# Eight slots for loaded weight tiles instead of ten, six slots for split tiles instead of five, in an eight-core transformer block

## The chip, the cores and the metric

One Trainium2 chip, all 8 cores. Every core runs the same program on its own two batches (128 tokens) and reads all weights. The metric is the device time in microseconds (us) of the slowest core; the number shown is the median of several runs.

## The reference, cut to what matters

```python
x = x + _L0_xattn_ref(_layernorm(x), ctx_512, Wq, Wkv_expand, Wout)   # 16 heads of 64, causal, q @ k / 8
x = x + _L0_attn_ref(_layernorm(x), Wq, bq, Wk, bk, Wv, bv, Wo, bo)   # 16 heads of 64, scores / 4, no mask
x = x + _L0_ffn_ref(_layernorm(x), W0, bias0, W1, bias1)              # 1024 -> 4096, exact gelu, -> 1024
```

x is 16 x 64 x 1024 in float32, the context 16 x 1601 x 256, of which the causal mask leaves the first 64 rows in use. The weights are float32: 1024 x 1024 for the projections, 2048 x 256 for context keys and values, 4096 x 1024 and 1024 x 4096 for the feed-forward part. Together they are 58 tiles of 1 MB (128 partitions x 2048 float32), which each core loads once.

## The kernel before, in words

The weights arrive as tiles 0 to 57, in the order of use. Tile 0 is C_K (context keys), 1 to 4 C_Q, 5 C_V, 6 to 9 C_O; 10 to 21 the self-attention's query, key and value tiles, 22 to 25 its output (S_O); 26 to 41 the up projection (UP), 42 to 57 the down projection (DOWN). A tile is 4 blocks of 128 x 512.

SyncE issues all loads from one queue, in order (`load`, L296; the last two tiles in pieces, L292). Tile t goes to slot t % RAW of `raw`, an SBUF buffer with RAW slots. Before it may be issued, the tile that was in the slot, t - RAW, must be done with.

Matrix products take a weight in one of two ways. Seven tiles are "native" (0, 1, 2, 5, 6, 7 and 35, the list NATIVE): TensorE reads them straight from `raw`, and the slot is free when TensorE is done (the semaphore `used`). The other 51 are split: ScalarE writes a rounded copy into `w_hi` (`round_tile`, L372), VectorE writes the rest, raw minus rounded, into `w_lo` (`lower_piece`, L546), and TensorE multiplies by both (`accumulate`, L739). Their `raw` slot is free as soon as VectorE has written w_lo (the semaphore `ready`), whether TensorE has used the tile or not. `w_hi` and `w_lo` have SPLIT slots each. ScalarE may round into a slot when TensorE has used the split tile that sat there, SPLIT split tiles earlier.

The order of each engine's work is written out by hand. ScalarE's list mixes `round_to(t)` (round all tiles up to t) with evacuations of PSUM, softmax exponentials and gelus. VectorE's list mixes `lower_to(t)` with the norms (`norm`, L563 to L573), softmax steps and residual additions. Both are strictly in order: an instruction that waits holds up all behind it. In the feed-forward part two calls on ScalarE depend on SPLIT:

```python
            round_to(UP + SPLIT)
            for g in range(UPS):
                act.wait_ge(used, UP + (g + 1) * PARTS)
...
                round_to(UP + (g + 1) * PARTS - 1 + SPLIT)
                take_hidden(g)
                round_to(UP + (g + 1) * PARTS + SPLIT)
```

There UPS is 8 and PARTS 2; the gelu of group g (L514) reads the sum of tiles UP + 2g and UP + 2g + 1; `take_hidden(g)` (L504) copies it once TensorE has transposed it. TensorE transposes group g (`hidden_T`, L1005) after the first tile of group g + 1, the last group after the first down tile. HALVED (8) says from which tile on a tile is split in two or more pieces. `keep_clock` issues small idle products on TensorE around the norms.

Of the kernel before, what the change touches and what calls it, by code (L numbers as in the profile page):

```python
# [68 lines left out]
SPLIT_TILES = [t for t in range(TILES) if t not in NATIVE]  # L69

IDLE_PRODUCTS = 13
RAW = 10
HALVED = 8
SPLIT = 5


def self_tile(which, half):
# [70 lines left out]
def split_pieces(t):  # L148

    return [n for n in range(pieces(t)) if n not in FLOAT_PIECES.get(t, [])]  # L150


def pieces_before(t):
    return sum(len(split_pieces(n)) for n in SPLIT_TILES if n < t)
# [7 lines left out]
def split_use(t):  # L162

    return SPLIT_TILES.index(t)


def build(nc, x, ctxT, weights, biases, out):
    with ExitStack() as stack:
        def sb(name, shape, dt=F32):
            return stack.enter_context(nc.sbuf_tensor(name, shape, dt))  # L170
# [4 lines left out]
        def sem(name):  # L175
            return stack.enter_context(nc.semaphore(name))


        raw = sb("raw", [P, RAW, BLOCKS, COLS])
        w_hi = sb("w_hi", [P, SPLIT, BLOCKS, COLS], F32R)  # L180
        w_lo = sb("w_lo", [P, SPLIT, BLOCKS, COLS], F32R)

# [52 lines left out]
        x_landed, ctx_landed, bias_landed = sem("x_landed"), sem("ctx_landed"), sem("bias_landed")  # L235
        landed = [sem(f"landed{s}") for s in range(RAW)]
        part_landed = {(t, m): sem(f"part_landed{t}_{m}") for t in TRANSFER_ENDS for m in range(len(TRANSFER_ENDS[t]))}
# [43 lines left out]
        def _(sp):  # L281
            def load(t):
                if t - RAW in NATIVE:

                    sp.wait_ge(used, t - RAW + 1)
                elif t >= RAW:

                    sp.wait_ge(ready, pieces_before(t - RAW + 1))
                if t in TRANSFER_ENDS:
                    begin = 0  # L290
                    for m, end in enumerate(TRANSFER_ENDS[t]):
                        sp.dma_start(flat_tile(raw[:, t % RAW])[:, begin:end], flat_tile(weights[t])[:, begin:end])\  # L292
                            .then_inc(part_landed[t, m], 16)
                        begin = end
                else:
                    sp.dma_start(raw[:, t % RAW], weights[t]).then_inc(landed[t % RAW], 16)  # L296
# [53 lines left out]
        def _(act):  # L350
            rounded = 0

            def round_to(last):

                nonlocal rounded
                for t in range(rounded, min(last + 1, TILES)):
                    if t not in NATIVE:
                        round_tile(t)
                rounded = max(rounded, last + 1)

            def round_tile(t):
                if t not in TRANSFER_ENDS:
                    act.wait_ge(landed[t % RAW], 16 * (t // RAW + 1))
                slot = split_use(t) % SPLIT
                if split_use(t) >= SPLIT:

                    act.wait_ge(used, SPLIT_TILES[split_use(t) - SPLIT] + 1)
                for n in split_pieces(t):
# [137 lines left out]

            round_to(UP + SPLIT)
            for g in range(UPS):
# [625 lines left out]
```

## Time and profile before

| what | value |
|---|---|
| median of 3 runs | 197.06 us (197.03 to 198.3) |
| the profiled execution, its own time | 197.17 us |
| span of its slowest core (core 7) | 195.2 us |
| spans of the 8 cores | 192.5 to 195.2 us |
| TensorE, VectorE, ScalarE busy | 90%, 77%, 66% of the span |
| DMA queue 1, share of 16 engines | 94.6% |

The span is the time from the first to the last instruction of a core; the execution's own time is 2.0 us more. The shares are averages over the whole span.

### The profile page before, as it was taken

Reading aid. Unit: us, or ns where it says so; the run is one execution under the profiler, and the core shown is the slowest. Engines: PE = TensorE matmul, PEld = TensorE weight load, DVE = VectorE, ACT = ScalarE, POOL = GpSimd, SP = SyncE. Lnnn points to the kernel's source line nnn. Section 1 sums busy time; section 2 is a strip of 40 time slices with the busy share of each in tenths; the row PEclk is TensorE's granted clock in tenths of the full one; section 3 lists DMA queues with packets and bytes.
Section 4 is the critical chain, followed back from the end, with each engine's and each line's share of the span. In section 5 each row is a group of like instructions: output and inputs, shape, how many; then the busy total and the mean of one; then the engine's idle time right before and its main releaser. Section 6 shows DMA issues by size and latency. Waiting matters only on the chain.

```text
span 195.1 us, 2618 instructions; the slowest of 8 cores (192.5 to 195.2 us)
## 1 busy us (share of the span) xinstructions
PE 175.1 (90%) x1055; PEld 131.6 (67%) x1055; DVE 150.1 (77%) x128; ACT 128.4 (66%) x122; POOL 7.9 (4%) x18
## 2 busy tenths in 40 slices
PE   0389899999999999999999999999999996977793
PEld 0334376655887887877787877876678895755472
DVE  1470457579589997798998789999899687786883
ACT  2221742499663778587378687989899856567580
POOL 3630000000010000000000010000000000000000
PEclk9999999999999999999999999999999999999999
DMA  6899999999999999999999999999999999999923
GB/s 188 254 334 319 344 353 322 353 339 324 363 348 333 354 339 329 349 338 299 314 344 322 341 339 339 348 346 329 354 333 346 346 338 336 359 338 317 280 97 108
DMA packets 9685, 62.22 MB, mean 319 GB/s; under 512 B 1081, under 2 KB 1721, under 8 KB 2507
## 3 DMA queue, kind: packets, MB, share of 16 engines
q1 hardware_dynamic: 9675, 62.08, 94.6%
q8 instruction: 8, 0.13, 0.3%
q14 instruction: 2, 0.02, 0.0%
HBM read 61.55 MB, written 0.52 MB: 318 GB/s over the span
## 4 chain that ended last, share of the span: by engine, by line
issue 30%; DMA 30%; PE 28%; DVE 5%; ACT 3%; POOL 1%; SPq 1%; POOLq 0%; ACTq 0%
DMA raw<-in_weights 30%; PE accs L739 21%; DVE w_lo L546 3%; ACT w_hi L372 2%; PE bank_s L829 1%; PE accs L1061 1%; PE bank_s L1064 1%; PE bank_t L841 1%; DVE stats L565 1%; SPq L296 1%; DVE res L563 1%; PE accs L864 1%; PE accs L758 1%; DVE halfs L573 1%; PE bank_t L1005 0%
## 5 line engine op out<-in xcount | busy, mean ns | idle before, releaser
L546 DVE TENSOR_TENSOR w_lo<-raw,w_hi 128x2048 fp32r<-128x2048 f32 (+2 forms) x61 | 115.2, 1918 | 20.1 <-ACT w_hi L372 20.0
L372 ACT ACTIVATE w_hi<-raw 128x2048 fp32r<-128x2048 f32 (+2 forms) x61 | 97.6, 1618 | 24.7 <-DMA raw<-in_weights 18.0
L739 PE MATMUL accs<-w_hi,xT_hi 128*128 128x512 f32 x116 | 46.8, 404 | 1.2 <-DVE w_lo L546 1.2
L739 PE MATMUL accs<-w_lo,xT_hi 128*128 128x512 f32 x116 | 45.4, 391 | 0.0
L739 PE MATMUL accs<-w_hi,acts 128*128 128x512 f32 x104 | 31.0, 397 | 0.0
L739 PEld LDWEIGHTS accs<-w_hi,xT_hi 128*128 128x128 f32 x116 | 21.8, 188 | 7.0 <-issue 2.2
L739 PEld LDWEIGHTS accs<-w_lo,xT_hi 128*128 128x128 f32 x116 | 21.8, 188 | 4.2
L739 PEld LDWEIGHTS accs<-w_hi,acts 128*128 128x128 f32 x104 | 19.4, 188 | 4.5 <-issue 0.2
L739 PE MATMUL bank_s<-w_hi,acts 128*128 128x512 f32 x32 | 13.6, 425 | 5.7 <-DVE w_lo L546 5.7
L739 PE MATMUL accs<-raw,xT 128*128 128x512 f32 x32 | 14.7, 596 | 0.0
L739 PE MATMUL bank_s<-w_lo,acts 128*128 128x512 f32 x32 | 12.7, 395 | 0.0
L739 PEld LDWEIGHTS bank_s<-w_hi,acts 128*128 128x128 f32 x32 | 6.0, 188 | 8.8 <-DVE w_lo L546 4.1
L739 PE MATMUL accs<-raw,ctx_T 128*128 128x512 f32 x16 | 9.3, 724 | 1.2 <-DMA raw<-in_weights 1.2
L739 PEld LDWEIGHTS accs<-raw,xT 128*128 128x128 f32 x32 | 5.8, 190 | 6.3 <-issue 6.2
L779 PE MATMUL bank_t<-ident,turned 128*128 128x128 f32 x16 | 3.1, 353 | 7.7 <-DVE turned L573 7.7
L739 PE MATMUL accs<-w_lo,acts 128*128 128x512 f32 x24 | 9.4, 390 | 0.0
L402 ACT ACTIVATE flat<-accs 128x512 f32<-128x512 f32 x8 | 4.8, 596 | 6.8 <-PE accs L739 6.7
L779 PEld LDWEIGHTS bank_t<-ident,turned 128*128 128x128 f32 x16 | 2.4, 182 | 7.9 <-issue 7.4
L565 DVE BATCH_NORM_STATS2 stats<-res 128x6 f32<-128x512 f32 x6 | 4.1, 691 | 4.5 <-DMA res<-in_x 4.3
L1025 PE MATMUL bank_s<-w_hi,acts 128*128 128x256 f32 x24 | 7.0, 294 | 0.0
L739 PEld LDWEIGHTS accs<-raw,ctx_T 128*128 128x128 f32 x16 | 3.5, 233 | 5.2 <-issue 5.0
L758 PE MATMUL accs<-bias_parts,pick 128*128 128x512 f32 x16 | 6.9, 444 | 0.0
(96 smaller groups left out, 193.7 us busy)
## 6 DMA issues: line engine op xcount, KB each, us to landing
raw<-in_weights SPq DMA_DIRECT2D x56, 1024.0 KB, 18.7
raw<-in_weights SPq DMA_DIRECT2D x3, 512.0 KB, 26.8
res<-in_x SPq DMA_DIRECT2D x1, 512.0 KB, 3.5
raw<-in_weights SPq DMA_DIRECT2D x1, 256.0 KB, 26.6
raw<-in_weights SPq DMA_DIRECT2D x2, 128.0 KB, 23.1
out<-res SPq DMA_DIRECT2D x1, 256.0 KB, 2.5
out<-res SPq DMA_DIRECT2D x2, 128.0 KB, 1.9
ctx_T<-in_ctxT SPq DMA_DIRECT2D x1, 128.0 KB, 3.2
```

The costliest lines, as they stand in the source:

```text
L296: sp.dma_start(raw[:, t % RAW], weights[t]).then_inc(landed[t % RAW], 16)
L372: nc.scalar.activation(flat_tile(w_hi[:, slot])[:, part], flat_tile(raw[:, t % RAW])[:, part], ACT.Copy).then_inc(hi_done, 1)
L402: nc.scalar.activation(flat[use % 2][:], acc[a % ACCS], ACT.Copy).then_inc(acc_taken[a % ACCS], 1)
L546: nc.vector.tensor_tensor(flat_tile(w_lo[:, slot])[:, part], flat_tile(raw[:, t % RAW])[:, part], flat_tile(w_hi[:, slot])[:, part].bitcas ...
L563: nc.vector.tensor_tensor(res[:, cols], res[:, cols], acc[bank], ALU.add).then_inc(acc_taken[bank], 1)
L565: last = nc.vector.bn_stats(stats[:, h, :], res[:, cols])
L573: nc.vector.tensor_scalar(dst[:, cols], res[:, cols], mv[:, 0:1], rstd[:], ALU.subtract, ALU.mult).then_inc(xn_done, 1)
L739: last = nc.tensor.matmul(bank, tokens, w, start=start and n == 0, stop=stop and n == len(passes) - 1)
L758: nc.tensor.matmul(bank, pick[:, row], bias_parts[:, half_cols(h)], start=True, stop=False)
L779: last = nc.tensor.transpose(bank_t[use % 2][:, here], xn[:, cols], ident[:])
L829: last = nc.tensor.matmul(bank_s[own, cols], qT[head, i, own], kT[head, h * PAIRS + i, own], start=True, stop=True)
L1025: done = nc.tensor.matmul(quarters[q], hidden[:, j * per + b], w[:, slot, per + b, q * QUARTER:(q + 1) * QUARTER], start=False, stop=False)
```

## The change

```diff
 IDLE_PRODUCTS = 13
-RAW = 10
+RAW = 8
 HALVED = 8
-SPLIT = 5
+SPLIT = 6
```

Nothing else is edited. `raw` shrinks by two slots of 8 KB per partition, `w_hi` and `w_lo` grow by one such slot each, so the same memory is used. Through the constants, a load waits for the tile 8 before it instead of 10, rounding waits for the split tile 6 before instead of 5, and the two feed-forward calls above round one tile further ahead.

## Rows read from the trace of the kernel before

A row of a stretch (groups 4 and 13) has: from and to; its length; busy us and instructions of TensorE, its weight loads, VectorE, ScalarE and GpSimd; the granted TensorE clock; the DMA share; GB/s. A row with "DMA to landing" has least, median and most time from issue to landing of the loads in the row before it. In q1: packets, MB, share of 16 engines.

**Rows 1.** The page: span, busy time, DMA share in 40 slices
```profile
span 195.1 us, 2618 instructions; the slowest of 8 cores (192.5 to 195.2 us)
...
PE 175.1 (90%) x1055; PEld 131.6 (67%) x1055; DVE 150.1 (77%) x128; ACT 128.4 (66%) x122; POOL 7.9 (4%) x18
...
DMA  6899999999999999999999999999999999999923
```
**Rows 2.** The page: DMA queue; then the last two issues of tile 57, core 7
```profile
q1 hardware_dynamic: 9675, 62.08, 94.6%
...
L292 SPq DMA_DIRECT2D raw<-in_weights x2: 2387/3992/5598, 162.8 to 168.4; - x2
...
DMA to landing us min/median/max: 20.4/23.1/25.8
```
**Rows 3.** The page: the chain that ended last, by line
```profile
DMA raw<-in_weights 30%; PE accs L739 21%; DVE w_lo L546 3%; ACT w_hi L372 2%; PE bank_s L829 1%; PE accs L1061 1%; PE bank_s L1064 1%; PE bank_t L841 1%; DVE stats L565 1%; SPq L296 1%; DVE res L563 1%; PE accs L864 1%; PE accs L758 1%; DVE halfs L573 1%; PE bank_t L1005 0%
```
**Rows 4.** Stretch 115 to 138 us; then the six loads issued from 122 to 138
```profile
115.00:138.00 23.00, 23.00 (x106) 16.92 (x105) 22.97 (x11) 19.71 (x19) 0.00 (x0) 1.00 1.00 346
...
DMA to landing us min/median/max: 13.6/16.1/18.6
```
**Rows 5.** Core 7, loads at L296: up to 106.5 us; that at 106.3; that at 116.9
```profile
L296 SPq DMA_DIRECT2D raw<-in_weights x37: 327/328/943, 1.7 to 106.3; - x37
...
DMA to landing us min/median/max: 16.6/16.6/16.6
...
L296 SPq DMA_DIRECT2D raw<-in_weights x1: 328/328/328, 116.9 to 116.9; - x1
```
**Rows 6.** Core 7, VectorE in order of time, from 114.57 us
```profile
114.57 15.50 DVE L546 TENSOR_TENSOR w_lo<-raw,w_hi 128x2048 fp32r<-128x2048 f32 x7
```
**Rows 7.** Loads for tiles 36 and 38 on core 3
```profile
L296 SPq DMA_DIRECT2D raw<-in_weights x1: 327/327/327, 107.6 to 107.6; - x1
...
DMA to landing us min/median/max: 14.6/14.6/14.6
...
L296 SPq DMA_DIRECT2D raw<-in_weights x1: 328/328/328, 118.2 to 118.2; - x1
```
**Rows 8.** First loads of core 7: x (512 KB), then tile 0
```profile
DMA to landing us min/median/max: 4.2/4.2/4.2
...
DMA to landing us min/median/max: 8.2/8.2/8.2
```
**Rows 9.** Cores: span and mean granted clock
```profile
core 3: 193.1 us, clock 1.000
...
core 7: 195.2 us, clock 0.991
```
**Rows 10.** Who waited for whom, core 7
```profile
ACT w_hi L372 <- PE accs L739: 6.7, 5, 2.8
```
**Rows 11.** Core 7, ScalarE in order of time
```profile
147.01 0.58 ACT L514 ACTIVATE halfs<-accs 128x512 f16<-128x512 f32 x1
148.69 1.92 ACT L372 ACTIVATE w_hi<-raw 128x2048 fp32r<-128x2048 f32 x1 [1.11 <-DMA raw<-in_weights]
...
153.08 0.58 ACT L514 ACTIVATE halfs<-accs 128x512 f16<-128x512 f32 x1
```
**Rows 12.** Core 7, TensorE in order of time
```profile
147.84 0.40 PE L1005 MATMUL bank_t<-ident,halfs 128*128 128x128 f16 x4
...
153.71 0.40 PE L1005 MATMUL bank_t<-ident,halfs 128*128 128x128 f16 x4 [1.24 <-ACT halfs L514]
...
155.86 0.40 PE L739 MATMUL bank_s<-w_hi,acts 128*128 128x512 f32 x1
...
157.74 0.39 PE L739 MATMUL bank_s<-w_hi,acts 128*128 128x512 f32 x1
```
**Rows 13.** Two stretches, columns as in Rows 4
```profile
166.00:169.00 3.00, 1.23 (x9) 0.97 (x8) 2.85 (x2) 2.13 (x3) 0.00 (x0) 1.00 1.01 347
169.00:172.40 3.40, 3.40 (x14) 3.00 (x13) 3.22 (x4) 2.00 (x2) 0.00 (x0) 0.50 0.99 342
```

## Prediction, before the change was run

> **What bounds the kernel now.** I read the page from the top. TensorE is busy for 90% of the span, VectorE for 77%, but the DMA row is nines from the third slice to the 38th [rows 1]. Queue 1 moves 62 MB and its packets fill 94.6% of the time of 16 engines [rows 2]: 0.946 x 195.1 = 184.6 us. The last piece of tile 57 is issued at 168.4 and lands 20.4 later, at 188.8 [rows 2]. A stretch in the middle confirms it: 115 to 138 us has a DMA share of 1.00 at 346 GB/s [rows 4]. A tile of 1.05 MB then takes 1.05 / 0.346 = 3.0 us, and 58 of them some 180 us. So the end is the end of the stream of weights plus the handling of the last tile. What starts the stream late, makes it pause or slows it costs time one for one; anything else must delay the very last tile's handling.
>
> The chain looks different: it gives the loads 30% and the products at L739 21% [rows 3]. In it a load counts from its issue, and most of that time it stood behind other loads of the same queue. In 115 to 138 us TensorE is busy for all 23.0 us and VectorE for 22.97, while the DMA engines also never rest [rows 4]. Compute is behind there after the second norm and is catching up, the loads running ahead of it. The `raw` slots are what lets them run ahead. The question is whether eight still do.
>
> **Part 1, eight raw slots.** No instruction is added or removed: still 62 load instructions, with the same bytes. Each waits for a tile two places later. As long as a compute step isn't itself late, its times stay as they are, so the old trace gives the new issue times: the slot that tile t will need is the one that tile t + 2 needed before, and SyncE issues in order. So tile t goes out about when tile t + 2 goes out now. What is late shows in the time left from then to t's landing of today.
>
> I went through tiles 8 to 55 on every core in this way. The tightest is tile 36 each time. It needs tile 28's w_lo, which VectorE writes just after the norm before the feed-forward part: from 114.57 on, seven of them in 15.50 us, 2.2 us each [rows 6]. On core 7 the 37th load (tile 36) goes out at 106.3 and lands 16.6 later, at 122.9 [rows 5]. Tile 38 is issued at 116.9 [rows 5], and that becomes tile 36's issue. Left are 122.9 - 116.9 = 6.0 us. On core 3, the one with least: 107.6 + 14.6 - 118.2 = 4.0 us [rows 7]. Tiles 37 and 43 come next, with somewhat more left, and if 36 slips they gain the same slip as room, so these shortages don't add up.
>
> How long does a tile of 1 MB need when hardly anything is queued ahead of it? The trace doesn't show it, so I bound it. From below: 512 KB of x, first in an empty queue, took 4.2 us [rows 8], and 1 MB can't be quicker. From above: tile 0 took 8.2 us with 640 KB ahead of it and all streams just starting [rows 8]. Between them: 4.2 plus the other half megabyte at 346 GB/s, 0.52 / 0.346 = 1.5, makes 5.7 us. I take 5.7, as the x row is the nearer one. Then core 7 loses nothing and core 3 loses 5.7 - 4.0 = 1.7 us. Core 3 ends 2.1 us before core 7 [rows 9], so its loss stays hidden, barely. With the lower bound no core loses anything (core 3: 0.2). With the upper bound core 7 loses 2.2 us and core 3 4.2, which is 2.1 past today's end.
>
> The 16 DMA engines don't finish a tile together, so the early ones may rest for a moment at tile 36 even where the last one doesn't. I take 0.2 us for that on the slowest core. A shallower queue costs no rate otherwise: the stretch of 115 to 138 us runs at 346 GB/s although the loads issued from 122 to 138 land in 13.6 to 18.6 us, four to six tiles deep and not the full ten [rows 4].
>
> The Trainium skill (DMA: Bandwidth & Descriptors, section on the anatomy of one DMA, measured on the GpSimd path) fits a transfer as about 2.0 us plus the bytes at 436 GB/s. By that estimate 1 MB takes 4.4 us, core 7 has 1.6 us to spare, core 3 loses 0.4, and the sum would be 0.2 us lower than mine; no row here shows 1 MB in an empty queue.
>
> **Part 2, six split slots.** The sixth slot lets ScalarE round a tile earlier. It waits for TensorE to free a slot 5 times, 6.7 us in all [rows 10]. Behind these waits stands VectorE, but in those stretches VectorE has its own backlog: after each norm it writes one w_lo after another, 2.2 us each, with the rounded tile long there [rows 6]. And TensorE, busy for 23.00 of 23 us, isn't waiting for either [rows 4]. I value the gain at nothing. The cover is VectorE's and TensorE's own work; if it were gone the gain could be up to 6.7 us in the middle, and still the stream of loads would set the end. The last tiles' slots have long been free, so nothing changes at the end.
>
> The same constant moves one thing the wrong way. In the feed-forward loop each gelu now stands behind one more rounding. While compute is behind the loads that is harmless. From tile 43 on the rounding waits for landing. Today the gelu of group 6 runs at 147.01 and tile 44 is rounded after it, at 148.69, when it lands [rows 11]. After the change tile 44 is rounded first, and the gelu starts at 148.69 + 1.9 = 150.6, 3.6 us later. Queued behind the gelu is nothing urgent, but TensorE waits for it: it begins the transposes behind tile 40 at 147.84 [rows 12], which read the gelu's result, and will stand there for some 3 us. Then the gelu of group 7, at 153.08 today [rows 11], comes after the rounding of tile 46, at about 155.9, which adds a short second stop (today TensorE waits 1.24 us for it [rows 12]). In all TensorE falls back by some 3 us at tile 43.
>
> The cover: a down tile costs TensorE 157.74 - 155.86 = 1.9 us [rows 12], and they land every 3.0 us, so it gains 1.1 us a tile and is level again three or four tiles later, near tile 48, with nine to go. ScalarE would need w_hi slots from TensorE, but six slots leave it free: a rounding waits for the tile 6 places before it, which landed 18 us earlier. No raw slot depends on TensorE there. I cost it at 0.
>
> The idle time may cost clock. On core 7 TensorE was busy for 1.23 of 3.00 us before 169 and ran the next 3.4 us at a granted clock of 0.50, the 1.2 GHz level [rows 13]. That costs 3.4 / 2 = 1.7 us of TensorE's work, and at 1.1 us a tile it is made good in two more tiles. The sum with or without it is the same. The Trainium skill (TensorE: Matmul & The Clock Gate, section HAM oscillation) says that waiting for DMA between bursts drops the clock and each burst then starts cold; the rows at 166 and 169 agree (0.50), and by that rule alone every down tile would run at the lower level, 3.8 us against 3.0, which is the second rival below.
>
> **Sum.** 197.17 own time, of which 195.2 is the span and 2.0 lies around it; part 1 on the slowest core +0.2; part 2 +0.0: 197.4. The profiled execution was 0.1 above the median of 197.06, so I forecast 197.3 us.
>
> **Rivals.** (a) The stream pauses at tile 36: slower. Place: VectorE's late w_lo of tile 28. It decides once 1 MB needs over 6 us in a nearly empty queue. With 8.2 us it costs 2.2, so 199.3 us; with 7 us 1.0, so 198.1. For it: core 3 has less left than core 7 [rows 5, 7]. Against: when one core pauses, the others' streams may gain. (b) The clock falls in the down part and stays low: 13 down tiles at 3.8 instead of 3.0 us would cost up to 10 us, but it takes a fall in each tile; today it fell once in core 7 and never in core 3 [rows 9]. One or two falls more are made good, and if one hits the last tiles (3 us of products after the last landing) it costs up to 1.5: 198.8 us. (c) Faster: the stream has hidden pauses that earlier rounding removes, or ends with its engines better balanced. At most the stream's unfilled time is to be had. From the first load at 1.7 [rows 5] to the last landing at 188.8 are 187.1 us, against 184.6 filled [rows 2]: 2.5 us, some of it the start. Half of it gives 197.3 - 1.2 = 196.1 us. Against: the DMA share is 1.00 [rows 4]. That the change doesn't do what it says, by running out of memory or by another order of tiles, is excluded by the arithmetic of the slots.
>
> **How the numbers follow.** My forecast 0.76 (own range 196.7 to 198.0), (a) 0.15, (b) 0.04, (c) 0.05. A measurement of this kernel can tell about 1%, 2 us, from no change. Faster than 195.1: only the far end of (c), 0.04 with what I haven't thought of. Slower than 199.0: the upper part of (a) and (b), 0.13. Within 1%: 0.83. The range goes from (c) at half, 196.1, to (a) at its upper bound, 199.3.
>
> **What would show it.** Right: the DMA row stays at nines; tile 36 is issued near 117 and lands near 123; the waits of ScalarE for TensorE's slots shrink from 6.7 us; the gelus of groups 6 and 7 move from 147 and 153 to about 150.6 and 155.9; TensorE idles some 3 us near 149; the last landing stays near 189. Wrong: a hole in the DMA row near 117 to 122 us or at tile 43, or a span over 197 us, would speak for (a); a clock of 0.50 over many stretches after 150 for (b); a last landing before 187.5 for (c).

## The result: slower by 1.3%

| | before | changed |
|---|---|---|
| median, all runs of the comparison | 197.82 us (15 runs) | 200.07 us (15 runs) |
| ratio, 95% interval | | 1.0127 [1.0102, 1.0151] |
| profiled execution, own time | 197.17 us | 199.82 us |
| span of the slowest core | 195.2 us | 197.9 us (core 1) |

The forecast was 197.3 us with 196.1 to 199.3 as its range, and "within 1%" at 0.83. The time came out above the range: rival (a), the pause of the stream of weights. Taken as a difference it costs 2.3 us (200.07 - 197.82) or, by the ratio, 2.5 us, against the 2.2 us that I had given (a) at its upper bound; the kernel before also came out 0.8 us higher over 15 runs than over the first three. In a few executions (here two of 211 us before and one of 215 us after) the cores of one die or both have a lower granted clock and the time is longer; the ratios leave these out.

The page of the changed kernel: span, DMA share in 40 slices, GB/s in the same slices, and queue 1 with packets, MB and share of 16 engines.

```profile
span 197.9 us, 2617 instructions; the slowest of 8 cores (195.6 to 197.9 us)
...
DMA  6999999999999999999999975999999999999942
GB/s 160 272 295 338 344 343 361 315 354 348 326 341 346 336 354 353 334 353 329 341 306 334 331 285 175 301 308 331 346 346 343 338 341 354 348 331 340 292 174 106
...
q1 hardware_dynamic: 9675, 62.08, 93.8%
```

The same bytes move, but the row of nines [rows 1] now has a 7 and a 5 in slices 24 and 25, and the rate there falls to 285 and 175 GB/s. The two slices behind them, at 301 and 308, aren't back at the old pace either. Stretches of core 1 show it closer (columns as in [rows 4]):

```profile
116.00:118.00 2.00, 1.69 (x13) 1.02 (x13) 2.00 (x3) 1.11 (x3) 0.00 (x0) 1.00 0.75 307
118.00:121.00 3.00, 3.00 (x15) 2.43 (x14) 3.00 (x2) 3.00 (x2) 0.00 (x0) 1.00 0.17 27
121.00:125.00 4.00, 4.00 (x22) 3.17 (x21) 4.00 (x3) 4.00 (x5) 0.00 (x0) 1.00 0.92 332
125.00:130.00 5.00, 5.00 (x27) 3.96 (x26) 5.00 (x4) 3.75 (x4) 0.00 (x0) 1.00 1.04 283
130.00:138.00 8.00, 8.00 (x39) 5.67 (x38) 8.00 (x5) 7.59 (x8) 0.00 (x0) 1.00 0.97 316
```

From 118 to 121 us the core gets 27 GB/s, while TensorE, VectorE and ScalarE work without a break. Nothing in compute shows the loss; it only appears when the missing bytes are due. Against the old 346 GB/s [rows 4] the five stretches lack 2 x 39 + 3 x 319 + 4 x 14 + 5 x 63 + 8 x 30 = 1646 KB, or 4.8 us of stream. A third of it (555 KB, 1.6 us) is lost after 125 us, at a DMA share of about 1.0: the engines are busy again but each byte takes longer. The row from 121 to 125 hides that the stream comes back fast before it slows:

```profile
122.00:125.00 3.00, 3.00 (x17) 2.33 (x16) 3.00 (x2) 3.00 (x4) 0.00 (x0) 1.00 1.02 396
```

The same core of the kernel before had 324, 311, 350, 349 and 345 GB/s in the five stretches; against these the lack is 1520 KB, 4.4 us. Its span grew by about as much, from 193.4 to 197.9 us. The span of the slowest core grew by only 2.7 us, because another core is the slowest now (core 7 before, core 1 after). Core by core the spans grew by 1.1 (core 6) to 4.6 us (core 3), 3.1 on the mean.

The loads around it on core 1: the 36th and 37th load (tiles 35 and 36) and the next one, by issue and time to landing.

```profile
L296 SPq DMA_DIRECT2D raw<-in_weights x1: 328/328/328, 110.7 to 110.7; - x1
...
DMA to landing us min/median/max: 8.4/8.4/8.4
...
L296 SPq DMA_DIRECT2D raw<-in_weights x37: 327/328/1126, 1.7 to 119.1; - x37
...
DMA to landing us min/median/max: 6.2/6.2/6.2
...
L296 SPq DMA_DIRECT2D raw<-in_weights x1: 327/327/327, 121.3 to 121.3; - x1
...
DMA to landing us min/median/max: 8.2/8.2/8.2
```

Tile 35 lands at 119.1, the very moment at which tile 36 is issued. I call the time from the issue of a load to the landing of the one before it its **room**: here it is 0. The old trace of core 7 gave 120.4 - 116.9 = 3.5 us for this place. Tile 36 lands at 125.3, tile 37 at 129.5. Between tiles 35 and 37 lie 10.4 us where the old pace takes 6.

VectorE, which releases tile 36's slot, in the same core:

```profile
111.98 0.69 DVE L563 TENSOR_TENSOR res<-res,accs 128x512 f32<-128x512 f32 x1 [1.27 <-PE accs L739]
...
116.78 26.50 DVE L546 TENSOR_TENSOR w_lo<-raw,w_hi 128x2048 fp32r<-128x2048 f32 x12
```

The w_lo of tile 28 begins at 116.78; on the same core of the kernel before it began at 114.49. So the norm is 2.3 us later on core 1. The rows show one thing that came with it, far ahead of the norm (columns as in [rows 4]):

```profile
25.60:29.00 3.40, 3.40 (x12) 2.72 (x11) 2.29 (x1) 0.17 (x1) 0.00 (x0) 0.50 0.99 340
```

TensorE ran at a granted clock of 0.50, the 1.2 GHz level, for 3.4 us. No core of the kernel before had such a fall there. In the seven profiled executions, this one among them, in which load 36 waits for the norm and VectorE has no extra work, 11 of 56 cores had one between 24 and 27 us. They issued tile 36 at 118.2 to 120.1 us, 119.2 on the mean; the other 45 did at 116.8 to 119.0, 117.8 on the mean. That the early fall makes the norm late is my reading; no run isolates it.

**The gelus.** ScalarE and TensorE of core 1, in order of time:

```profile
148.34 1.91 ACT L372 ACTIVATE w_hi<-raw 128x2048 fp32r<-128x2048 f32 x1 [0.34 <-DMA raw<-in_weights]
...
153.31 0.57 ACT L514 ACTIVATE halfs<-accs 128x512 f16<-128x512 f32 x1
...
159.28 0.58 ACT L514 ACTIVATE halfs<-accs 128x512 f16<-128x512 f32 x1
```
```profile
148.06 0.40 PE L1005 MATMUL bank_t<-ident,halfs 128*128 128x128 f16 x4 [2.00 <-ACT halfs L514]
...
159.91 0.29 PE L1005 MATMUL bank_t<-ident,halfs 128*128 128x128 f16 x2 [1.35 <-ACT halfs L514]
```
```profile
146.00:148.40 2.40, 0.40 (x6) 0.35 (x6) 1.53 (x2) 2.06 (x3) 0.00 (x0) 1.00 0.98 365
148.40:151.90 3.50, 3.50 (x10) 2.75 (x10) 3.05 (x2) 2.75 (x3) 0.00 (x0) 0.51 1.00 342
```

The gelus of groups 6 and 7 run at 153.31 and 159.28, some 6 us later than before: about 3 for the extra rounding ahead of them, as forecast, and 3 for the pause (the times before are core 7's). TensorE now stops for 2.00 us in front of the transposes at 148.06, those of group 5. I had forecast some 3 us in front of group 6, one group later; there it doesn't stop at all, and in front of group 7 it stops for 1.35 us. It was busy for 0.40 of the 2.40 us up to 148.4, and the granted clock was 0.51 for the next 3.5 us, the 1.2 GHz level over nearly the whole stretch. Six of the eight cores have such a fall between 147 and 159 us. It isn't the sixth slot's alone: with eight raw and five split slots (e1) four cores had one between 152 and 159. The experiments show that the end doesn't see it. ScalarE's waits for a split slot, 6.7 us before [rows 10], have no row left in core 1's view of waits.

### The profile page after: what moved, and what is told of

Its sections match the earlier page's. It is cut to its first block, busy times and chain, and to the rows that moved or that the text cites. A ratio compares the mean times of both kernels' runs of the same rounds, so it can differ in the third digit from the quotient of the medians.

```text
span 197.9 us, 2617 instructions; the slowest of 8 cores (195.6 to 197.9 us)
## 1 busy us (share of the span) xinstructions
PE 176.5 (89%) x1055; PEld 133.5 (67%) x1055; DVE 149.8 (76%) x128; ACT 128.2 (65%) x122; POOL 7.9 (4%) x18
## 4 chain that ended last, share of the span: by engine, by line
issue 30%; DMA 27%; PE 19%; DVE 18%; ACT 3%; POOL 1%; SPq 1%; POOLq 0%
DMA raw<-in_weights 27%; DVE w_lo L546 15%; PE accs L739 11%; ACT w_hi L372 2%; PE bank_s L739 2%; PE bank_s L829 1%; PE accs L1061 1%; PE bank_t L841 1%; DVE stats L565 1%; DVE res L563 1%; PE bank_s L1064 1%; PE accs L864 1%; SPq L296 1%; DVE halfs L573 1%; PE bank_s L1065 0%
## 5 line engine op out<-in xcount | busy, mean ns | idle before, releaser
L739 PE MATMUL accs<-w_hi,xT_hi 128*128 128x512 f32 x116 | 48.1, 415 | 2.3 <-DVE w_lo L546 2.3
L739 PE MATMUL accs<-w_lo,xT_hi 128*128 128x512 f32 x116 | 47.0, 405 | 0.0
L739 PEld LDWEIGHTS accs<-w_hi,xT_hi 128*128 128x128 f32 x116 | 22.6, 195 | 8.5 <-issue 3.4
L739 PEld LDWEIGHTS accs<-w_lo,xT_hi 128*128 128x128 f32 x116 | 22.6, 195 | 4.5
L739 PE MATMUL accs<-raw,ctx_T 128*128 128x512 f32 x16 | 8.4, 660 | 0.1
L1025 PE MATMUL accs<-w_hi,acts 128*128 128x256 f32 x24 | 6.7, 281 | 0.0
```

What stands on the lines that cost most here:

```text
L739: last = nc.tensor.matmul(bank, tokens, w, start=start and n == 0, stop=stop and n == len(passes) - 1)
L1025: done = nc.tensor.matmul(quarters[q], hidden[:, j * per + b], w[:, slot, per + b, q * QUARTER:(q + 1) * QUARTER], start=False, stop=False)
```

## The experiments

Theory A: the stream pauses because load 36 goes out only after the second norm, with too little left in the queue. Theory B: the sixth split slot costs, through the late gelus and the clock. All ratios below are to the kernel before, run on the same chip in the same series.

### The two parts apart, on a chip with slower streams

```diff
# e1: eight raw slots alone          # e3: nine raw slots alone
-RAW = 10                            -RAW = 10
+RAW = 8                             +RAW = 9
```

> Eight raw slots, split slots left at five. Theory A (the stream of loads pauses because tile 36 goes out only after the second norm): the whole loss is here, ratio 1.010 to 1.015 to the kernel before, and the DMA row has the same hole near 118 to 121 us. Theory B (the sixth split slot does it, by rounding ahead of the gelus, idle TensorE and a lower clock): ratio 1.000 to 1.003 and no hole.

> Nine raw slots, five split slots: tile 36 goes out where tile 37 did, about 108.5 us on core 7, and the first load behind the norm is tile 37, which has one tile more ahead of it. Theory A: no hole or one under 1 us, ratio 1.000 to 1.004. A theory in which depth itself gives rate (fewer loads in flight are slower everywhere) expects about half the loss, ratio 1.006.

```diff
# e2: the kernel before, load 36 also waits for the w_lo of tile 28
                     sp.wait_ge(ready, pieces_before(t - RAW + 1))
+                if t == 36:
+                    sp.wait_ge(ready, pieces_before(29))
```

> Ten raw and five split slots as before, with one wait added: load 36 also waits for the w_lo of tile 28. Theory A: this one late load makes most of the loss. Tile 36 goes out near 117 us and lands 5 to 6.5 us later; ratio 1.005 to 1.012. If instead the shallow queue after it (one load each 2.2 us) is what costs, the loss here is half or less of the changed kernel's, as loads 37 to 40 go out together right behind 36. Theory B: ratio 1.000.

Measured: e1 1.0036 [1.0000, 1.0073], e2 0.9996 [0.9965, 1.0027], e3 0.9998 [0.9962, 1.0035]. Nine slots cost nothing, as A has it. But e1 and e2 came out well below A's numbers (1.010 to 1.015 and 1.005 to 1.012), so both of these expectations missed. The kernel before took 202.0 us on this chip, 4 us more than on the first. Tiles 35 and 36 on core 3, the slowest, of e1:

```profile
L296 SPq DMA_DIRECT2D raw<-in_weights x1: 328/328/328, 110.0 to 110.0; - x1
...
DMA to landing us min/median/max: 13.3/13.3/13.3
...
L296 SPq DMA_DIRECT2D raw<-in_weights x1: 328/328/328, 118.4 to 118.4; - x1
...
DMA to landing us min/median/max: 8.4/8.4/8.4
```

Tile 35 lands at 123.3, tile 36 is issued at 118.4: a room of 4.9 us, not 0. VectorE's time is the same as on the first chip, but on this core the stream is 4 us behind by then, so it has more left to do when the late load comes. On the mean of the eight cores it is 2.7 us behind (tile 35 lands at 121.8, against 119.1 in the first changed run), and the room is 3.5 us against 1.3; single cores of e1 range from 1.2 to 5.0. I refined A before going on: a pause needs a room below some 2.5 us. The traces of the next two series don't show so sharp a limit.

### The changed kernel again, the order of the gelus, and seven slots

> The changed kernel itself again, eight and six slots, as the yardstick beside the others of this series. If the chip streams as fast as the first one (kernel before near 197 us), ratio 1.010 to 1.015. If it streams slower (near 202 us) theory A gives less, 1.003 to 1.006, as in the run with eight raw slots alone, since the loads are then less far ahead of VectorE; theory B (sixth split slot) gives 1.010 or more on either chip.

```diff
# e6: the changed kernel, in ScalarE's feed-forward list
-            round_to(UP + SPLIT)
+            round_to(UP + SPLIT - 1)
...
-                round_to(UP + (g + 1) * PARTS - 1 + SPLIT)
+                round_to(UP + (g + 1) * PARTS - 2 + SPLIT)
                 take_hidden(g)
-                round_to(UP + (g + 1) * PARTS + SPLIT)
+                round_to(UP + (g + 1) * PARTS - 1 + SPLIT)
# e7: seven raw slots alone
-RAW = 10
+RAW = 7
```

> The changed kernel, eight and six slots, but the feed-forward loop rounds no further ahead of each gelu than before (the list of ScalarE as with five slots). Theory A (stream pause): same time as the changed kernel. Theory B (TensorE idle behind late gelus, clock falls): the gelus of groups 6 and 7 are back near 147 and 153 us, TensorE has no 3 us gap near 149, and the ratio comes down by 0.003 to 0.008 below the changed kernel's.

> Seven raw slots, five split slots, to enlarge the raw slots' share. Loads 35 and 36 both wait behind the second norm (tile 35 for w_lo of 28, near 117 us), so by theory A the hole grows by about one tile, 3 us: ratio 1.02 to 1.03. If raw slots cost little, under 1.012.

Measured: e5 0.9993 [0.9962, 1.0024], e6 1.0003 [0.9966, 1.0040], e7 1.0132 [1.0080, 1.0184]. The same kernel that lost 1.3% on the first chip loses nothing on this one (kernel before: 201.8 us). For a slow stream A had expected 1.003 to 1.006, so e5 came out below that too. It speaks against B, which had 1.010 or more on either chip: the late gelus cost nothing here, and taking them back gained nothing. Seven slots lose 1.3% here, less than the 2 to 3% I expected. There tile 35 is the late load, with a room between -0.2 and 1.5 us on the eight cores (negative: issued after the landing).

In a third series the changed kernel and eight raw slots alone stood side by side:

> The changed kernel itself, beside the two others of this series. Theory A: 1.010 to 1.015 if the landing of tile 35 comes before 120 us, 0.998 to 1.005 if it comes after 121 us, on most cores.

> Eight raw slots, five split slots, beside the changed kernel. Theory A: the same ratio as the changed kernel, within 0.004, since the sixth split slot is worth nothing. If it is lower by more, the sixth slot costs; if higher, it helps.

Measured: e11 1.0009 [0.9972, 1.0046], e12 1.0025 [0.9993, 1.0057] (kernel before: 201.1 us). Within the uncertainty the sixth split slot is worth nothing either way.

No loss in the time doesn't mean that the stream didn't pause. Here is the slowest core of e11, core 4, with a room of 1.5 us at tile 36:

```profile
118.00:120.00 2.00, 2.00 (x11) 1.63 (x10) 2.00 (x2) 2.00 (x2) 0.00 (x0) 1.00 0.52 193
120.00:122.00 2.00, 2.00 (x11) 1.65 (x10) 2.00 (x2) 2.00 (x3) 0.00 (x0) 1.00 0.41 102
```

The slowest core of e5 falls to 98 GB/s from 120 to 122 us at a room of 3.4. So on the slower chips the pause is smaller and missing on some cores, but not gone. The mean room of the eight cores is 3.3 us in both runs, and tiles 35 and 37 land 7.2 (e5) and 7.1 us (e11) apart, where it was 6.3 in the kernel before and 8.7 in the first changed run. A pause of some 0.8 us is within what these ratios can't tell from nothing.

### Taking the room away

If room is what counts, a later norm must bring the loss back on a slow chip, with eight slots and not with ten. So VectorE got work whose results nobody reads, behind the second norm:

```diff
             norm(2, S_O + O_TILES - 1, A_SO)
+            nc.vector.tensor_tensor(v[:], res[:], res[:], ALU.subtract)
+            nc.vector.tensor_tensor(xn, res[:], res[:], ALU.subtract)
```

> The kernel before (ten and five slots) with about 2.4 us of extra VectorE work (two subtractions over 128 x 1024 whose results nobody reads) between the second norm and the w_lo of tile 28. Theory A (the stream pauses when fewer than some 2.5 us of loads are left at the issue of tile 36 or 38): ten slots have some 8 us left there, 5.6 after the delay, so no pause, ratio 1.000 to 1.003. Theory C (lateness of compute costs by itself): ratio 1.010.

> The changed kernel (eight and six slots) with the same 2.4 us of VectorE work in the same place. The two chips of the earlier runs streamed slower and had 3 to 4 us of loads left at tile 36, where the chip of the first comparison had 0 to 2. Theory A: this takes the room away on any chip, and the loss comes back: 0.008 to 0.015 above the changed kernel in the same series, and landing 35 to landing 43 takes 28 us or more on most cores. Theory C: the same extra as with ten slots.

Measured: with ten slots (e9) 0.9969 [0.9946, 0.9992], with eight (e10) 1.0121 [1.0083, 1.0159]; the changed kernel of this series without the extra work had 1.0009. The page's DMA rows of e9 and e10:

```profile
DMA  6999999999999999999999999999999999999802
```
```profile
DMA  5999999999999999999999967999999999999932
```

And the stretches from 118 to 122 us, first of e9, then of e10:

```profile
118.00:120.00 2.00, 2.00 (x10) 1.68 (x9) 2.00 (x2) 1.52 (x1) 0.00 (x0) 1.00 1.04 373
120.00:122.00 2.00, 2.00 (x10) 1.42 (x8) 2.00 (x2) 2.00 (x3) 0.00 (x0) 1.00 1.03 348
```
```profile
118.00:120.00 2.00, 2.00 (x11) 1.63 (x10) 2.00 (x2) 2.00 (x2) 0.00 (x0) 1.00 0.39 160
120.00:122.00 2.00, 2.00 (x10) 1.58 (x9) 2.00 (x2) 2.00 (x3) 0.00 (x0) 1.00 0.39 66
```

The same lateness of VectorE leaves the stream at 348 to 373 GB/s with ten slots and drops it to 160 and 66 GB/s with eight. These two rows alone look much like those of e11, which lost nothing; the eight cores together tell the difference. The mean room is 0.6 us in e10 against 3.3 in e11, and tiles 35 and 37 land 9.3 us apart against 7.1, and 6.4 in e9. The pair e9 and e10, which differ in nothing but the two numbers of slots, shows the cause: a late release of tile 28's slot costs 1.2% when the room is gone. On the first chip itself the two parts were not run apart; that its 1.3% has this cause rests on its trace, with a mean room of 1.3 us. That e9 is a little faster than the kernel before, by 0.3%, isn't explained.

### How large, and which part of it

```diff
# e13: e9 with e2's wait for load 36     # e14: e10 with e6's order of gelus
# e15: e10 with two more such subtractions, into kT and xT
# e16: e9 with RAW = 9
```

> Ten and five slots, the 2.4 us of VectorE work behind the second norm, and load 36 alone made to wait for the w_lo of tile 28; loads 37 to 39 go out right behind it, not 2.2 us apart. Theory A1 (only the one late load counts): as the changed kernel with the late norm, 1.010 to 1.015. Theory A2 (the loads that trickle behind it add): half of that, 1.003 to 1.008.

> The changed kernel with the late norm, but ScalarE rounds no further ahead of the gelus than with five slots. Theory A: the same as with the late norm alone, 1.010 to 1.015, though TensorE's gap before the last groups is gone. If the later gelus cost, 1.008 or less.

> The changed kernel with twice the extra VectorE work behind the second norm, 4.7 us. Theory A: with no room left the further 2.4 us go one for one into the end: 1.021 to 1.027. If some other cover exists, under 1.018.

> Nine raw and five split slots with the late norm of 2.4 us. The first load behind the norm is 37; the earlier run with nine slots had 6 to 9 us of loads left there, so some 4 to 6 remain. Theory A: no pause, 0.997 to 1.003.

Measured: e13 1.0125 [1.0077, 1.0172], e14 1.0101 [1.0056, 1.0145], e15 1.0246 [1.0195, 1.0297], e16 1.0003 [0.9977, 1.0028]. One late load alone makes the whole loss (e13, theory A1), with ten slots and the loads behind it issued at once; a further share of up to 1 us for the loads behind it isn't excluded by these intervals. The order of the gelus still changes nothing clear of noise (e14 against e13 in this series, and against e10 in another). Once the room is gone, lateness goes about one for one into the end: 2.4 us more work, and 1.0246 against e10's 1.0121 (another series) is 2.5 us of 201 more; against e14 of the same series it is 2.9. Nine slots have room enough even for the late norm. In e15 the queue is dry for a while on core 0:

```profile
118.00:120.00 2.00, 2.00 (x10) 1.66 (x9) 2.00 (x3) 2.00 (x2) 0.00 (x0) 1.00 0.65 258
120.00:122.00 2.00, 1.13 (x5) 0.59 (x4) 2.00 (x2) 2.00 (x3) 0.00 (x0) 1.00 0.11 45
122.00:124.00 2.00, 0.84 (x4) 0.74 (x5) 2.00 (x2) 1.37 (x1) 0.00 (x0) 1.00 0.00 0
```

### A repair that moved the pause

```diff
# e4 in the changed kernel, e8 in the kernel before
-            lower_to(UP + 1)
+            lower_to(UP + 2)
             norm(2, S_O + O_TILES - 1, A_SO)
```

> The changed kernel (eight and six slots) with VectorE writing the w_lo of tile 28 before the second norm and not after it. Tile 36 then goes out some 8 us earlier, and the norm about 1 us later. Theory A: the hole goes or shrinks to under 1 us, ratio 1.002 to 1.006. Theory B: no gain, ratio 1.013 or, with the later norm, up to 1.018.

> The kernel before (ten and five slots) with VectorE writing the w_lo of tile 28 before the second norm. The earlier run with this order and eight and six slots was slower than expected. If the order itself costs (the norm, and with it TensorE's feed-forward part, start later and something late depends on it), it costs here too, ratio 1.005 or more; if the loads set the end, 1.000.

Measured: e4 1.0128 [1.0076, 1.0180], against 1.0036 for eight slots alone in that series, so the repair made it worse; e8 0.9988 [0.9948, 1.0027]. Stretches of core 3 of e4:

```profile
118.00:120.00 2.00, 2.00 (x10) 1.63 (x9) 2.00 (x2) 2.00 (x3) 0.00 (x0) 1.00 1.05 369
...
122.00:124.00 2.00, 2.00 (x12) 1.47 (x11) 2.00 (x2) 2.00 (x2) 0.00 (x0) 0.81 0.98 320
...
142.00:145.00 3.00, 3.00 (x11) 1.97 (x9) 1.41 (x1) 2.04 (x2) 0.00 (x0) 0.81 0.19 52
```

The hole near 119 is gone, as meant, but there is one at 142 to 145 us, 52 GB/s. There tile 43 waits for the slot of tile 35, a native tile, which TensorE must finish with. TensorE is late because its granted clock is 0.81 from 122 us on, on cores 0 to 3: they issue tile 43 at 142.3 to 142.9 us, cores 4 to 7 at 138.2 to 140.4. Cores 4 to 7, at full clock, keep 284 to 382 GB/s from 142 to 145 us and have spans of 197.2 to 199.0 us, against 200.8 to 202.4. So the repair does what it was meant to where the clock stays up. In all eight executions of e4 at least four cores had a mean granted clock of 0.91 to 0.93; where the other executions lose their time isn't shown. Core 2 of e8 has the same level and no hole:

```profile
123.00:190.00 67.00, 65.24 (x310) 52.83 (x309) 55.31 (x33) 52.44 (x49) 0.00 (x0) 0.81 0.97 323
```

With ten slots the same slow TensorE costs nothing clear of noise, though in 12 of the 13 executions of e8 two or more cores had a mean granted clock of 0.92 to 0.93. Why this order brings the lower clock in so many executions isn't shown; no other profiled run had it from 122 us on. The Trainium skill (TensorE: Matmul & The Clock Gate, section Seeing it yourself) tells of a third level of 13/16 that takes a whole die. The 0.81 here is that figure. That it takes the whole die agrees with e4 alone: in e8 it came on cores 2 and 3 at 122 us and on cores 0 and 1 only at 161, and in e6 (cores 2 and 3) and e7 (cores 0 and 1), from 161 and 163 us on, the other two cores of the die never showed it.

## Why the prediction was wrong

**Right:** the stream of weights sets the end; tile 36 behind the w_lo of tile 28 is the tightest load; the sixth split slot gains nothing, and the late gelus cost TensorE a stop that is made good (e6, e12, e14), though at group 5 and not at group 6. The place and the mechanism of rival (a) were named. The likeliest case was not this one, and the range fell short.

**The step that failed: "As long as a compute step isn't itself late, its times stay as they are, so the old trace gives the new issue times"**, and with it a loss of 0 for core 7. I took one execution's times as fixed to a tenth of a microsecond and argued from a reserve of that size. On core 7 the issue of tile 36 came at 117.9, not 116.9, and it took 6.6 us to land, not 5.7; on core 1 it was issued at 119.1, where the old trace had given 116.8. Over the eight cores the issues moved by -1.2 to +2.3 us. Here are both terms on core 7, the issues and landings of tiles 36 and 37:

```profile
L296 SPq DMA_DIRECT2D raw<-in_weights x1: 328/328/328, 117.9 to 117.9; - x1
...
DMA to landing us min/median/max: 6.6/6.6/6.6
...
L296 SPq DMA_DIRECT2D raw<-in_weights x1: 328/328/328, 120.1 to 120.1; - x1
...
DMA to landing us min/median/max: 9.6/9.6/9.6
```

Tile 36 lands at 124.5 where it had landed at 122.9 [rows 5]: 1.6 us lost against my 0. The price of one load, "I take 5.7", was too low for the cores that mattered: 4.8 (cores 2, 5 and 6) to 6.9 (core 4) were measured, within my bounds of 4.2 and 8.2, and 5.7 is also their mean. The issues and landings of all eight cores show a pattern that I had no term for. In each of the pairs 0 and 1, 2 and 3, 4 and 5, 6 and 7 the core that issues tile 36 first has it in 4.8 to 5.4 us, and the other in 6.1 to 6.9; in e13 it is 4.7 to 5.0 against 6.5 to 7.3 (times from each core's own start). With a reserve of 0.3 us between 5.7 and 6.0, an error of 1 us in either term decides the sign, and I should have given rival (a) at least an even chance. The old trace showed it too: core 6, which ended only 0.1 us before core 7, had 5.7 us left, no reserve at all. That it then lost least, 1.1 us, is luck as far as my account goes.

**The second: "these shortages don't add up", and the 0.2 us for engines that rest a moment.** Tile 37, issued at 120.1, lands at 129.7, 5.2 us after tile 36 and not 3. On the mean of the eight cores tile 36 lands 0.9 us later than before, tile 37 2.2, tile 43 2.9 and the last tile 2.7: most of the loss comes behind tile 36. After the pause and a first burst the stream is slow, at 283 GB/s for five microseconds and 316 for eight [above, core 1]. The other cores are slow too, at 261 to 323 GB/s from 125 to 130 us where they had 338 to 352, though cores 2, 5 and 6 had kept 309 to 336 GB/s from 118 to 121 us. So on core 1 the pause costs about half as much again as its own length. e13, in which the later loads stood behind load 36 at once, lost the same within 1 us, so their trickle isn't the main part of it. What slows the stream after the pause stays open. That the cores meet at the memory would fit, the pattern of the pairs above all; no run here tells it apart.

**The third: "Core 3 ends 2.1 us before core 7 [rows 9], so its loss stays hidden".** I compared each core's loss with its own reserve and let only core 7 count. All eight spans grew, core 3's by 4.6 us, and they are 195.6 to 197.9 us now.

**Not forecast at all:** the size differs from series to series. On two of them, with the kernel before at 201.8 and 201.1 us, the change cost nothing measurable (e5, e11), and eight slots alone measured 1.0036 [1.0000, 1.0073] on a third (e1). Work on the core keeps its pace there (tile 36 is issued at 118.1 to 118.3 us on the mean, against 117.8), and the stream doesn't (tile 35 lands at 121.4 to 121.8, against 119.1), so the loads are further behind at the norm and have more room. A slower stream hides most of the change; a faster one shows it. The later series each ran on a chip of their own, so whether the chip or the hour makes the stream slow isn't told apart.

The Trainium skill (DMA: Bandwidth & Descriptors, section on the anatomy of one DMA) would have priced the load at 4.4 us, an estimate for the GpSimd path. The measured 4.8 to 6.9 us from SyncE's queue are all above it, so by that rule the change looked safer still.

## What to carry to other kernels

Where one stream sets the end, judge a smaller ring of buffers by its room: at each load, the landing of the one before minus the new issue time. Keep 4 us or more here (an estimate: the slowest core of e5 still showed a pause at 3.4, and e16, with 3.5 to 6.0 at its late load, tile 37, lost nothing), and give a reserve below the scatter of two executions an even chance of being gone. A ring is sized by the longest stop of whoever frees its slots, a norm here, not by the mean pace, and one late load is enough. When a change's effect seems to vanish on another chip, add lateness on purpose to old and new kernel: the difference between the two tells whether the reserve is used up.

## What the runs showed of the hardware

In the changed kernel 1 MB from an almost empty queue (a room of 0 to 1.9 us) took 4.8 to 6.9 us from issue to landing, against 3.0 from tile to tile in the running stream. Of two neighbouring cores (0 and 1, 2 and 3, and so on) the one that issued first had it in 4.8 to 5.4, the other in 6.1 to 6.9. After the pause core 1's stream ran at 396 GB/s for 3 us and then at 283 to 316 for 13 us, at a DMA share near 1.0, where the same core had run at 345 to 349. A granted clock of 0.81 came on cores 0 to 3 from 122 us on in e4, and on cores 2 and 3 from 122 us on in e8. And the same kernel took 197.8 us in the first series and 201.1 to 202.0 in four later ones, each on another chip.
